# Nine tables kept on chip, four of them looked up unsplit in the first half, with other load and work orders

**Trace summary.** One profiled execution on the slowest core, in us unless ns is written; L12 is line 12 of the kernel. 1 busy time (PEld: TensorE's weight loads), 2 busy tenths in 40 slices (PEclk: granted clock), 3 DMA queues, 4 the chain that ended last, 5 costly groups with the idle time before them and its releaser, 6 DMA issues.

```text
span 454.0 us, 7868 instructions
## 1 busy us (share of the span) xinstructions
PE 373.2 (82%) x2944; PEld 360.8 (79%) x2944; DVE 252.6 (56%) x718; ACT 196.8 (43%) x379; POOL 285.2 (63%) x294
## 2 busy tenths in 40 slices
PE   0366417799768999799989999999699999998966
PEld 0365316799768999798979899989699899998955
DVE  4255162887753885576459458855574759333221
ACT  1113414434531555244624564456225653565433
POOL 6764334777777777777777777777776677730000
PEclk9968756899986999899989999999889999999999
DMA  5547551232266224512362158325621273110000
GB/s 124 153 145 201 147 104 28 74 92 74 72 86 152 53 66 100 145 52 54 79 158 67 51 81 150 79 53 80 154 73 47 64 126 86 53 46 24 10 16 2
DMA packets 30053, 38.86 MB, mean 86 GB/s; under 512 B 7248, under 2 KB 24280, under 8 KB 29888
## 3 DMA queue, kind: packets, MB, share of 16 engines
q1 hardware_dynamic: 20784, 19.46, 21.2%
q0 software_dynamic: 9216, 18.89, 15.5%
q10 hardware_dynamic: 16, 0.01, 0.0%
HBM read 35.18 MB, written 0.01 MB: 78 GB/s over the span
## 4 chain that ended last, share of the span: by engine, by line
PE 44%; POOL 20%; DMA 13%; SPq 13%; issue 7%; ACT 2%; DVE 1%; ACTq 0%
POOL rows L219 20%; PE ps_feat L255 15%; PE ps_gram L278 15%; DMA rows<-in_tbl,ids_now 11%; PE ps_mlp L287 9%; SPq L160 6%; PE ps_feat L237 3%; DMA ids_row<-in_ids_kept 2%; SPq L192 2%; PE ps_mlp L315 2%; SPq L180 1%; DVE hot L555 1%; SPq L166 1%; ACT feat L396 1%; SPq L194 1%
## 5 line engine op out<-in xcount | busy, mean ns | idle before, releaser
L219 POOL DMA_INDIRECT rows<-in_tbl,ids_now x288 | 284.6, 988 | 116.6 <-issue 83.5
L255 PE MATMUL ps_feat<-hot,table_hi 125*128 125x256 f32 x512 | 136.9, 304 | 43.3 <-DVE table_lo L541 37.2
L555 DVE TENSOR_SCALAR hot<-ids_row,row_no 125x256 fp32r<-125x256 int32 x512 | 157.8, 383 | 23.7 <-DMA ids_row<-in_ids_kept 19.7
L278 PE MATMUL ps_gram<-feat 128*128 128x108 f32 x1024 | 133.0, 286 | 12.8 <-ACT feat L396 8.2
L255 PEld LDWEIGHTS ps_feat<-hot,table_hi 125*128 125x128 f32 x512 | 104.8, 205 | 44.8 <-issue 33.9
L278 PEld LDWEIGHTS ps_gram<-feat 128*128 128x128 f32 x1024 | 127.8, 203 | 15.4 <-ACT feat L396 10.4
L255 PE MATMUL ps_feat<-hot,table_lo 125*128 125x256 f32 x512 | 133.2, 297 | 0.0
L255 PEld LDWEIGHTS ps_feat<-hot,table_lo 125*128 125x128 f32 x512 | 104.9, 205 | 0.0
L380 DVE COPY z<-ps_gram 32x208 f32<-32x208 f32 x128 | 46.9, 367 | 100.5 <-PE ps_gram L278 98.4
L396 ACT COPY feat<-ps_feat 128x512 f32<-128x512 f32 (+1 forms) x80 | 75.7, 969 | 18.3 <-PE ps_feat L237 10.2
L380 ACT COPY z<-ps_gram 32x208 f32<-32x208 f32 x128 | 41.6, 325 | 59.7 <-PE ps_gram L278 57.8
(11 more groups left out here) (31 smaller groups left out, 199.3 us busy)
## 6 DMA issues: line engine op xcount, KB each, us to landing
ids_row<-in_ids_kept SPq DMA_DIRECT2D x32, 256.0 KB, 8.6
rows<-in_tbl,ids_now POOLq DMA_INDIRECT x288
table_lo_before<-in_tbl SPq DMA_DIRECT2D x8, 500.0 KB
dense<-in_dense_t SPq DMA_DIRECT2D x8, 128.0 KB
w_lo_before<-in_w SPq DMA_DIRECT2D x1, 1024.0 KB, 10.1
zp_lo_before<-in_dense_t SPq DMA_DIRECT2D x8, 128.0 KB
zp_lo_before<-z SPq DMA_DIRECT2D x16, 39.0 KB
zp_lo_before<-z SPq DMA_DIRECT2D x16, 36.0 KB
```

The lines of the kernel that those rows point to most:

```text
L219: nc.gpsimd.indirect_dma_start(rows[:, f, :], None, gathered[f], bass.IndirectOffsetOnAxis(ap=ids_now[:, t, f:f + 1], axis=0),).then_inc(r ...
L255: mm = nc.tensor.matmul(ps_feat[at % 2][:, k * HALF:(k + 1) * HALF], part[:, n, ch, :], hot[0:VROWS, u % HOTS, c, :], start=(ch == 0 and p ...
L278: mm = nc.tensor.matmul(ps_gram[at % 2][:, c, 0:4 * F], four, four.rearrange("d (j f) -> d j f", f=FPAD)[:, :, 0:F], start=True, stop=True)
L555: op = nc.vector.tensor_scalar(hot[0:VROWS, u % HOTS, c, :], ids_row[0:VROWS, at % IDS, n % 2, :], row_no[0:VROWS, ch:ch + 1], None, ALU.i ...
```

**Starting point.**

| | before |
| --- | --- |
| median of 3 runs | 451.27 us (449.39 to 454.81) |
| profiled execution: its own time / its span | 455.62 us / 454.0 us |
| PE busy | 373.2 us (82%) |
| DVE busy | 252.6 us (56%) |
| ACT busy | 196.8 us (43%) |
| POOL busy | 285.2 us (63%) |
| mean granted clock of TensorE | 0.929 |
| chain that ended last | PE 44%, POOL 20%, DMA 13%, SPq 13%, issue 7% |

**Reference program.**

```python
F = 26; D = 128; B = 2048
e = jnp.stack([tbl_f[ids[:, f]] for f in range(26)], axis=1)      # (2048, 26, 128)
combined = jnp.concatenate([e, r_dense_x[:, None, :]], axis=1)    # (2048, 27, 128)
interact = jnp.einsum('bfd,bgd->bfg', combined, combined)
z = interact[:, _TRIU_I, _TRIU_J]                                 # 351 products of pairs
h = jnp.concatenate([z, r_dense_x], axis=1)                       # 479
h = jnp.maximum(h @ W_top1 + b_top1, 0.0)                         # 512
h = jnp.maximum(h @ W_top2 + b_top2, 0.0)                         # 256
y = h @ W_top3
```

**Patch.**

- Nine tables are kept and not eight: the ninth has 1250 rows in 10 chunks. 17 tables are gathered.
- A table is loaded in two DMAs, of 112 and of 13 partitions; even tables are issued by SyncE, odd ones by ScalarE. ids rows 3 and 4 of the first half go ahead of the weights.
- In the first half tables 0 to 3 are looked up by one product with the unsplit table in place of two with its parts. Their split into parts comes behind the first half's look-ups.
- The rows buffer has 21 places, used in a ring, in place of 18.
- The one-hot buffer has 8 units of 2 chunks in place of 4 units of 4.
- The orders of turns, look-ups, products and layers in `even` and `odd`, and those of the other engines, are new. So is the last half: its high parts are made in two pieces, ScalarE issues four of the last nine packing DMAs, and layer 1 of the last half but one comes behind all products.
- Products use 123 of 128 feature columns as weights, and 27 of 32 partitions are copied to `z`.

```diff
-KEPT = 8
-CHUNKS, VROWS = 8, 125
-UNIT = 4
-UNITS = CHUNKS // UNIT
-HOTS = 4
-PAIRS = KEPT // 2
...
+VROWS, SPRAYED = 125, 112
+CHUNKS = [8] * 8 + [10]
+KEPT = len(CHUNKS)
+CHUNK_AT = [sum(CHUNKS[:n]) for n in range(KEPT + 1)]
+UNIT = 2
+UNITS = CHUNK_AT[KEPT] // UNIT
+HOTS = 8
+PAIRS = (KEPT + 1) // 2
+PAIR = [range(2 * p, min(2 * p + 2, KEPT)) for p in range(PAIRS)]
+WHOLE_FIRST = 4
+SPLIT_AT = {n: i for i, n in enumerate([*range(WHOLE_FIRST, KEPT), *range(WHOLE_FIRST)])}
...
 GATHERED = TABLES - KEPT
 GROUPS = [range(f, min(f + 4, GATHERED)) for f in range(0, GATHERED, 4)]
 TURNS = len(GROUPS)
+ROWS = GATHERED + 4
...
+FOUR = 3 * FPAD + F
...
 def feat_turns():
-    order = [("pair", 0, 0)]
-    for t in range(TILES):
+    order = []
+    for n in range(TURNS):
+        order += [("pair", 0, n), ("tile", 0, n)]
+    for t in range(1, TILES):
         h = t // 2
         if t % 2 == 0:
-            order += [("tile", t, 0), ("pair", h, 1), ("tile", t, 1), ("pair", h, 2), ("tile", t, 2),
-                      ("tile", t, 3), ("pair", h, 3), ("tile", t, 4)]
+            order += [("tile", t, 0), ("pair", h, 2), ("tile", t, 1), ("tile", t, 2), ("pair", h, 3), ("tile", t, 3),
+                      ("pair", h, 4), ("tile", t, 4)]
+        elif h + 1 < HALVES:
+            order += [("tile", t, 0), ("tile", t, 1), ("pair", h + 1, 0), ("tile", t, 2), ("tile", t, 3),
+                      ("pair", h + 1, 1), ("tile", t, 4)]
         else:
             order += [("tile", t, n) for n in range(TURNS)]
-            if h + 1 < HALVES:
-                order.append(("pair", h + 1, 0))
     return {x: n for n, x in enumerate(order)}
...
+        def load_table(eng, n):
+
+            x = kept[n].rearrange("(p c) d -> p (c d)", c=CHUNKS[n])
+            for rows_of in (slice(0, SPRAYED), slice(SPRAYED, VROWS)):
+                eng.dma_start(table[rows_of, CHUNK_AT[n]:CHUNK_AT[n + 1], :].rearrange("p c d -> p (c d)"),
+                              x[rows_of, :]).then_inc(table_landed[n], 16)
...
             load_ids_row(0, 0)
-            for n in range(KEPT):
-                load_table(n)
-                if n < IDS - 1:
-                    load_ids_row(0, n + 1)
+            load_table(sp, 0)
+            load_ids_row(0, 1)
+            load_table(sp, 2)
+            load_ids_row(0, 2)
+            load_table(sp, 4)
+            load_table(sp, 6)
+            load_table(sp, 8)
+            load_ids_row(0, 3)
             load_dense(0)
+            load_ids_row(0, 4)
             sp.dma_start(w1_sb[:], w1).then_inc(weights_landed, 16)
             sp.dma_start(w2_sb[:], w2.rearrange("(k p) m -> p k m", p=P)).then_inc(weights_landed, 16)
             sp.dma_start(w3_sb[:], w3).then_inc(biases_landed, 16)
             sp.dma_start(b1_sb[:], b1).then_inc(biases_landed, 16)
             sp.dma_start(b2_sb[:], b2).then_inc(biases_landed, 16)
-            load_ids_row(0, 3)
-            for t in range(TILES + 2):
+            load_ids_row(1, 0)
+            for t in range(1, TILES + 2):
                 h = t // 2
-                if t >= 2:
+                more = h + 1 < HALVES
+                if t % 2 == 0:
+                    if h < HALVES:
+                        load_ids_row(h, 4)
                     pack(t - 2)
-                if t % 2 == 0 and h + 1 < HALVES:
-                    load_ids_row(h + 1, 0)
-                if t % 2 == 1 and h + 1 < HALVES:
-                    for p in range(1, PAIRS):
-                        load_ids_row(h + 1, p)
-                    load_dense(h + 1)
+                    if more:
+                        load_ids_row(h + 1, 0)
+                else:
+                    if more:
+                        load_ids_row(h + 1, 1)
+                        load_ids_row(h + 1, 2)
+                    if t >= 2:
+                        pack(t - 2)
+                    if more:
+                        load_ids_row(h + 1, 3)
+                        load_dense(h + 1)
...
             for t in range(TILES):
                 for n, group in enumerate(GROUPS):
-                    if t >= 1:
-                        pool.wait_ge(turned, TURNS * (t - 1) + n + 1)
+                    if turns_before(t, group.stop - 1) > 0:
+                        pool.wait_ge(turned, turns_before(t, group.stop - 1))
                     for f in group:
                         nc.gpsimd.indirect_dma_start(
-                            rows[:, f, :], None, gathered[f],
+                            rows[:, row_at(t, f), :], None, gathered[f],
                             bass.IndirectOffsetOnAxis(ap=ids_now[:, t, f:f + 1], axis=0),
-                        ).then_inc(rows_landed[n], 16)
+                        ).then_inc(rows_landed[t % 2][n], 16)
...
             def look_up(h, p):
@@ -242,28 +292,34 @@
                     return
                 at = FEAT_AT["pair", h, p]
                 bank_free(at)
-                for k in range(2):
-                    n = 2 * p + k
-                    if h == 0:
-                        pe.wait_ge(lo_ready, n + 1)
-                    for half in range(UNITS):
-                        u = UNITS * (KEPT * h + n) + half
+                for k, n in enumerate(PAIR[p]):
+                    result = ps_feat[at % 2][:, k * HALF:(k + 1) * HALF]
+                    whole = h == 0 and n < WHOLE_FIRST
+                    if whole:
+                        pe.wait_ge(table_landed[n], 16 * 2)
+                    elif h <= 1:
+                        pe.wait_ge(lo_ready, SPLIT_AT[n] + 1)
+                    for i in range(CHUNKS[n] // UNIT):
+                        u = units_before(h, n) + i
                         pe.wait_ge(hot_built, u + 1)
                         for c in range(UNIT):
-                            ch = UNIT * half + c
-                            for part in (table_hi, table_lo):
-                                mm = nc.tensor.matmul(ps_feat[at % 2][:, k * HALF:(k + 1) * HALF],
-                                                      part[:, n, ch, :], hot[0:VROWS, u % HOTS, c, :],
-                                                      start=(ch == 0 and part is table_hi),
-                                                      stop=(ch == CHUNKS - 1 and part is table_lo))
+                            ch = UNIT * i + c
+                            first, last = ch == 0, ch == CHUNKS[n] - 1
+                            columns = hot[0:VROWS, u % HOTS, c, :]
+                            if whole:
+                                mm = nc.tensor.matmul(result, table[:, CHUNK_AT[n] + ch, :], columns.bitcast(F32),
+                                                      start=first, stop=last)
+                            else:
+                                nc.tensor.matmul(result, table_hi[:, CHUNK_AT[n] + ch, :], columns,
+                                                 start=first, stop=False)
+                                mm = nc.tensor.matmul(result, table_lo[:, CHUNK_AT[n] + ch, :], columns,
+                                                      start=False, stop=last)
                         mm.then_inc(hot_free, 1)
...
@@ -320,65 +377,70 @@
                 h = t // 2
                 turn(t, 0)
                 products(t - 1, 0)
-                look_up(h, 1)
-                turn(t, 1)
+                layer2(h - 3, 0)
                 products(t - 1, 1)
                 look_up(h, 2)
+                turn(t, 1)
+                layer2(h - 3, 1)
+                products(t - 1, 2)
                 turn(t, 2)
-                layer2(h - 3, 0)
-                products(t - 1, 2)
-                layer2(h - 3, 1)
-                turn(t, 3)
                 look_up(h, 3)
                 products(t - 1, 3)
                 layer3(h - 3)
+                turn(t, 3)
+                look_up(h, 4)
                 turn(t, 4)
 
             def odd(t):
                 h = t // 2
-                for b in range(BATCHES):
-                    turn(t, b)
-                    products(t - 1, b)
-                    layer1(h - 2, b)
+                turn(t, 0)
+                products(t - 1, 0)
+                layer1(h - 2, 0)
+                products(t - 1, 1)
+                turn(t, 1)
+                products(t - 1, 2)
+                layer1(h - 2, 1)
+                products(t - 1, 3)
+                look_up(h + 1, 0)
+                turn(t, 2)
+                layer1(h - 2, 2)
+                turn(t, 3)
+                layer1(h - 2, 3)
+                look_up(h + 1, 1)
                 turn(t, 4)
-                look_up(h + 1, 0)
 
             pe.wait_ge(ident_ready, 1)
-            look_up(0, 0)
-            for t in range(0, TILES, 2):
+            for n in range(TURNS):
+                look_up(0, n)
+                turn(0, n)
+            odd(1)
+            for t in range(2, TILES, 2):
                 even(t)
                 odd(t + 1)
             late = HALVES - 3
+            layer2(late, 0)
             products(TILES - 1, 0)
```

(277 more changed lines are left out.)

22 lines of the change are left out of this document (14 added, 8 removed).

**Outcome.** Change in run time: +1.2%.

The changed kernel takes 458.02 us (median of 10 runs, 455.88 to 459.09); the kernel before, run beside it, 452.79 us (10 runs, 449.39 to 454.81). The ratio is 1.0118, 95% interval 1.0084 to 1.0152: it became slower by about 1.2%. The profiled execution has a span of 456.3 us and a mean granted clock of TensorE of 0.954.

A forecast was written before the change was run, and what follows sets the result against it. The prediction took loads to bound the kernel up to the first product, then GpSimd and PE nearly level. From 451 us, 26 us saved at the start less some 2 to 13 us given back made 431 us, range 413 to 446.

The forecast's parts named there:

- The first half's look-ups end near 47 us and not 73: 26 us off the path.: At the start: look-up without splits and table loads and ids rows ahead of the weights save 26 us.
- Splits of four tables and the weights, now behind the first products, 2 to 3 us.: After the first products: the splits moved there give back 2 to 3 us of the 26 us gained.
- TensorE sets the steady pace: Steady part: TensorE (PE) replaces GpSimd, about 45 us a half, as last to end, at 47 us or so.
- seven halves give back 0 to 10 us: Steady part: with PE at 47 us or so a half, seven halves may lose 0 to 10 us.
- the sum for the steady part: Per half: gathers fall by 2.5 us; PE gains 20 matmuls, 2.4 us, less two transposes.
- The way in which the time ends slower: Rival: loads end no earlier and the ninth table's 17 us of PE are all paid; about 468 us, chance 0.05.
- GpSimd is no longer the last to end in the steady part: Steady part: one gather in 18 goes, 1.25 us a tile, so PE and not GpSimd ends last.

**Why the prediction was wrong.**

The prediction was 431 us, faster, in 413 to 446 us; the kernel took 458.02 us, slower than the 452.79 us before. The main cause is the order of VectorE's work. In each half the build of the next half's one-hot columns (5.0 us for 16) was put ahead of the unstage (VectorE's copy of looked-up rows into the features, 2.1 us) and of the copy that frees the PSUM buffer of the products. At the start the late table splits, such a build and the weights' split were put there. With the build alone moved behind two copies the kernel took 436.16 us; with the first copies alone put ahead of the late splits, and the weights split two tiles later, 448.45 us; with both 427.54 us. The engines did the same work in all of them.

- *"The first half's look-ups end near 47 us and not 73: 26 us off the path."* The mechanism was right and the size was off: they ended at 54 us, 19 us sooner. Two terms were missing. Before it empties the PSUM buffer of the first look-up, ScalarE has to split a table that lands at 28.4 us; TensorE waited 7.8 us for that. And an unsplit look-up of two tables takes 9.4 to 10.0 us (the second of them at a granted clock of 0.50 in its first 4 us), where one of split tables takes 3.8 us at the full clock.
- *"Splits of four tables and the weights, now behind the first products, 2 to 3 us."* This step failed. They were counted as work, not as a place in VectorE's order. The products of a tile are formed in four batches, 0 to 3, and have two PSUM buffers, so products 2 wait for the copy of products 0; that copy stood behind all of it, and TensorE waited 12.7 us in one piece. Behind that wait it ran for a while at the lower of its two clock levels, 1.2 and not 2.4 GHz (the granted clock was 0.60 in the mean from 72 to 78 us): 32 records of products took 5.99 us, against 3.42 us later on. The lead over the kernel before, 19.0 us at tile 0, was 9.2 us at tile 2: 9.8 us were lost and not 2 to 3. With the copies put first and the weights split later the kernel was 9.6 us faster.
- *TensorE sets the steady pace ("PE becomes it, at 47 us or so" a half), and seven halves give back 0 to 10 us.* This step failed for the kernel as it is, though its number was right for the engine it named. A half takes 46.4 us with TensorE busy 97% of the time, as the kernel showed once the build was moved; as changed, a half took 50.3 us, since a chain from ScalarE's split of the layers' input `zp` through VectorE's 5.0 us of builds and 2.1 us of unstage to the copy ended after TensorE had run out of work. Against 47.1 us before, five halves lost 16 us. VectorE is in no term of the sum for the steady part; that it was busy 35.82 of 50 us before did not show what its order could hold up.
- *The way in which the time ends slower: loads that end no earlier, and 17 us for the ninth table.* The time did end slower, for another reason. The last load that the chain waits for at the start landed at 28.4 us and not at 60.9, and with half of the ninth table's products left out (9.4 us) the time fell by 1.7 us only.
- *GpSimd is no longer the last to end in the steady part.* Right: its gathers were 20% of the chain that ended last, and TensorE waited 15.5 us for gathered rows; after the change both are at nothing. With both reorderings TensorE is busy 48.56 of 50 us in the middle, and GpSimd makes 41 gathers there, where 34 a half of 46.4 us would need 37.

The predicted 431 us is close to the 427.54 us of the kernel with both reorderings. That is in part luck: with both, the start gave 22.6 us at tile 0 and not 26, and the steady part did not give back 0 to 10 us but gained (46.4 us a half against 47.1). The loss against the prediction lies in the two places in which VectorE was out of order.

**What to carry to other kernels.**

When a change reorders engines that work through fixed orders, follow each two-buffer link once around: which copy frees the buffer for the next product, and what stands ahead of that copy in the other engine's order. An engine that is busy 63% of the span, as VectorE here, can set the time if a long, early job (a build for later, a split for later) is placed ahead of a short one that another engine waits for now; put the short one first. A new order is to be tested alone before work is blamed: here moving one call in one engine's order was worth 21.9 us, and the removal of 9.4 us of work 1.7 us.

**What the runs showed of the hardware.**

- An unsplit product of 256 columns counts two matmul records (64 for 32 products). In the row below 17 records took 3.83 us at a granted clock of 1.00, so a product takes about 0.45 us, where the two products with the parts take 0.24 us. The unsplit look-up saves the split, not time on TensorE. The Trainium skill, "FP8 and Floating Point Precision", section "TensorE Precision Notes", says that true FP32 takes 4 passes through the array; 0.45 us against 0.12 us for one product with a part agrees with that.

```profile
36.80 3.83 PE L310 MATMUL ps_feat<-hot,table_lo_before 125*128 125x256 f32 x17
```

- A short wait can cost more than its length. Of the changed kernel's six short waits for VectorE's copies, one of 1.24 us and five of 2.45 to 2.63 us, three came with a fall of the granted clock from 1.00 to 0.50, in the wait or about 1 us behind it (at 155.3, 257.7 and 308.9 us). Behind one wait of 2.45 us 16 records of products took 2.94 us (1.71 us elsewhere in the half), and the half from there was 50.7 us long; behind another, of 2.48 us, the clock stayed at 1.00, they took 1.94 us, and the half was 49.1 us long.
- With table loads cut at 112 partitions and issued from two queues the core's DMAs moved 199 GB/s in the first 20 us, at a DMA share of 0.86, and 260 GB/s at 1.05 between 12 and 17 us; with 125 partitions in one queue it was 138 GB/s at 0.60 and 179 GB/s at 0.71 in the same stretches, gathers counted in both. The Trainium skill, "DMA: Bandwidth & Descriptors", section "Why a DMA increments its semaphore by 16 and not by 1", gives a transfer the largest number of engines up to 16 that divides the outermost size of both its sides. By that rule, as an estimate that no trace here shows, it is 5 engines for 125 partitions and 16 for 112. The stretches agree in direction; no run tells the cut from the second queue.
